# Cross-attention set-up: a shorter first wait on weights, first loads and first k pieces on ScalarE's queue, output bias formed later

### What is the reference?

```python
# six blocks, each: x = layernorm(x + block(x)); x and ctx are 128 x 64 x 128 (8192 tokens of 128)
def _L0_xattn_ref(q, k, v, Wq, bq, Wk, bk, Wv, bv, Wo, bo):   # q = x, k = v = ctx_1024
    H = 16; HD = 8
    qh = (q @ Wq + bq).reshape(B, Tq, H, HD)
    kh = (k @ Wk + bk).reshape(B, Tk, H, HD)
    vh = (v @ Wv + bv).reshape(B, Tk, H, HD)
    logits = jnp.einsum('bqhd,bkhd->bhqk', qh, kh) / sqrt(HD)
    logits = jnp.where(causal, logits, -jnp.inf)              # not in the second layer
    attn = jax.nn.softmax(logits, axis=-1)
    out = jnp.einsum('bhqk,bkhd->bqhd', attn, vh).reshape(B, Tq, D)
    return out @ Wo + bo
x = _layernorm(x + L0_attn(x)); x = _layernorm(x + L0_xattn(x, ctx_1024, ctx_1024)); x = _layernorm(x + L0_ffn(x))
x = _layernorm(x + L1_attn(x)); x = _layernorm(x + L1_xattn(x, ctx_1024, ctx_1024)); x = _layernorm(x + L1_ffn(x))
```

### What was edited?

SyncE loads the q and k weights and their biases under one semaphore, and those of v and the output under another. ScalarE issues the first loads of x and ctx in the set-up block. VectorE waits for the four q and k loads alone. The products with the bias of v and the output bias leave the set-up block and stand after group 0's v, in the memory of `av_ps`, with the first scores behind them. The three k pieces of group 0 are issued by ScalarE after k's low part and before v is evacuated, in place of SyncE behind the 12 q pieces.

```diff
             def _(sp):
-                for dst, name in ((wq, "Wq"), (wk, "Wk"), (wv, "Wv"), (wo, "Wo")):
+                for n, name in enumerate(("bq", "bk")):
+                    sp.dma_start(rows[0:1, n, :], w[name].rearrange("(a d) -> a d", a=1)).then_inc(w_loaded, DMA)
+                for dst, name in ((wq, "Wq"), (wk, "Wk")):
                     sp.dma_start(dst[:, :], w[name]).then_inc(w_loaded, DMA)
-                for n, name in enumerate(("bq", "bk", "bv", "bo")):
-                    sp.dma_start(rows[0:1, n, :], w[name].rearrange("(a d) -> a d", a=1)).then_inc(w_loaded, DMA)
+                for dst, name in ((wv, "Wv"), (wo, "Wo")):
+                    sp.dma_start(dst[:, :], w[name]).then_inc(w_late, DMA)
+                for n, name in enumerate(("bv", "bo")):
+                    sp.dma_start(rows[0:1, 2 + n, :], w[name].rearrange("(a d) -> a d", a=1)).then_inc(w_late, DMA)
                 for qd in range(4):
                     src = w["Wo"][32 * qd:32 * qd + 32, :].rearrange("(j d) o -> d j o", d=HD)
-                    sp.dma_start(wo_p[32 * qd:32 * qd + 32, :], src).then_inc(w_loaded, DMA)
+                    sp.dma_start(wo_p[32 * qd:32 * qd + 32, :], src).then_inc(w_late, DMA)
+
+            @block.scalar
+            def _(act):
                 for u in range(2):
-                    load(nc.sync, u, u)
-                sp.wait_ge(w_loaded, 12 * DMA)
+                    load(nc.scalar, u, u)
...
-                dve.wait_ge(w_loaded, 12 * DMA)
+                dve.wait_ge(w_loaded, 4 * DMA)
...
                 nc.vector.tensor_copy(bcol[:, :], proj[0][:, 0:2]).then_inc(b_ready, 1)
-                nc.vector.tensor_copy(bv_w[:, :], proj[0][:, 128:256]).then_inc(b_ready, 1)
-                dve.wait_ge(w_cols, 2)
-                nc.vector.tensor_copy(bo_all[:, :], proj[1][:, 0:128]).then_inc(b_ready, 1)
...
-                nc.tensor.matmul(proj[0][:, 128:256], rows[0:1, 2, :], c.ones_row[0:1, :],
-                                 start=True, stop=True).then_inc(w_cols, 1)
-                pe.wait_ge(b_ready, 2)
-                nc.tensor.matmul(proj[1][:, 0:128], bv_w[:, :], wo[:, :], start=True, stop=False)
-                nc.tensor.matmul(proj[1][:, 0:128], c.ones_row[0:1, :], rows[0:1, 3, :],
-                                 start=False, stop=True).then_inc(w_cols, 1)
...
             place_q(0, 0, 0)
-            place_k(0, 0, 0)
             run_groups(sp, group)
...
+            pool.wait_ge(b_ready, 3)
             run_groups(pool, group)
...
-            for r in (X_T, Q, C_T, K, V):
+            for r in (X_T, Q, C_T, K):
                 for h in range(2):
                     evacuate(0, 0, 0, r, h)
+            act.wait_ge(k_lo_ok, 2)
+            for part, src in enumerate(PARTS[1]):
+                act.dma_start(k_st[32 * part:32 * part + 32, 0, :, :], src[:, :]).then_inc(k_placed[0], DMA)
+            for h in range(2):
+                evacuate(0, 0, 0, V, h)
             run_groups(act, group)
...
+            dve.wait_ge(w_cols, 2)
+            nc.vector.tensor_copy(bv_w[:, :], av_ps[:, 0:2, :].rearrange("p a q -> p (a q)")).then_inc(b_ready, 1)
+            dve.wait_ge(w_cols, 3)
+            nc.vector.tensor_copy(bo_all[:, :], av_ps[:, 2:4, :].rearrange("p a q -> p (a q)")).then_inc(b_ready, 1)
             row_max(0, 0)
...
-            for r in (X_T, Q, C_T, K, V):
+            for r in (X_T, Q, C_T, K):
                 for h in range(2):
                     prepare(0, 0, 0, r, h)
+            pe.wait_ge(w_late, 8 * DMA)
+            for h in range(2):
+                prepare(0, 0, 0, V, h)
...
+            nc.tensor.matmul(bv_cols, rows[0:1, 2, :], c.ones_row[0:1, :], start=True, stop=True).then_inc(w_cols, 1)
+            pe.wait_ge(b_ready, 2)
+            nc.tensor.matmul(bo_rows, bv_w[:, :], wo[:, :], start=True, stop=False)
+            nc.tensor.matmul(bo_rows, c.ones_row[0:1, :], rows[0:1, 3, :], start=False, stop=True).then_inc(w_cols, 1)
+            pe.wait_ge(b_ready, 3)
             scores(0, 0, 0, 0)
```

More of the change, by code:

```diff
@@ L240, in cross_attention @@
         w_loaded, w_ready, w_cols, b_ready = sem("w_loaded"), sem("w_ready"), sem("w_cols"), sem("b_ready")
+        w_late = sem("w_late")
         cleared, cleared1 = sem("cleared"), sem("cleared1")
@@ L318, in _ @@
                 for n in range(2):
-                    nc.tensor.matmul(proj[0][:, n:n + 1], rows_p[0:1, n, :], c.ones_row[0:1, 0:1], start=True, stop=True)
-                nc.tensor.matmul(proj[0][:, 128:256], rows[0:1, 2, :], c.ones_row[0:1, :],
-                                 start=True, stop=True).then_inc(w_cols, 1)
-                pe.wait_ge(b_ready, 2)
-                nc.tensor.matmul(proj[1][:, 0:128], bv_w[:, :], wo[:, :], start=True, stop=False)
-                nc.tensor.matmul(proj[1][:, 0:128], c.ones_row[0:1, :], rows[0:1, 3, :],
-                                 start=False, stop=True).then_inc(w_cols, 1)
+                    ins = nc.tensor.matmul(proj[0][:, n:n + 1], rows_p[0:1, n, :], c.ones_row[0:1, 0:1],
+                                           start=True, stop=True)
+                ins.then_inc(w_cols, 1)
         block = ctx.enter_context(nc.Block())
@@ L746, in group @@
                         project_o(n - 1, r - OUT, after_v=not is_last(n))
-            for r in (X_T, Q, C_T, K, V):
+            for r in (X_T, Q, C_T, K):
                 for h in range(2):
                     prepare(0, 0, 0, r, h)
+            pe.wait_ge(w_late, 8 * DMA)
+            for h in range(2):
+                prepare(0, 0, 0, V, h)
+            bv_cols = av_ps[:, 0:2, :].rearrange("p a q -> p (a q)")
+            bo_rows = av_ps[:, 2:4, :].rearrange("p a q -> p (a q)")
+            nc.tensor.matmul(bv_cols, rows[0:1, 2, :], c.ones_row[0:1, :], start=True, stop=True).then_inc(w_cols, 1)
[3 more added lines that the diff above has]
+            pe.wait_ge(b_ready, 3)
             scores(0, 0, 0, 0)
```

### Where does the old version spend its time?

How to read it: one execution, slowest core, us unless ns; L and a number is a source line. 1 busy time by engine, 2 the same in 40 slices (tenths; PEclk the granted TensorE clock), 3 DMA queues, 4 the chain that set the end, 5 groups by cost and what they waited for, 6 DMA issues and landing times. The chain is left out here.

```text
span 1802.2 us, 43054 instructions
## 1 busy us (share of the span) xinstructions
PE 1351.5 (75%) x16284; PEld 950.8 (53%) x16469; DVE 1106.6 (61%) x2895; ACT 686.9 (38%) x1042; POOL 530.7 (29%) x571
## 2 busy tenths in 40 slices
PE   2898468878846463599999899999466777645997
PEld 1666334545526452357766666676334545423665
DVE  5888536677756832256666566665436777754775
ACT  1333146555521020144444444444146556522331
POOL 4577600243253112000221022021200342241665
PEclk9999779999975555699999999999779999976998
DMA  1122335455534501220221221120235555422221
GB/s 47 48 79 72 84 79 125 113 147 153 110 100 126 167 12 56 59 58 21 67 61 39 48 60 43 32 60 13 57 84 117 144 143 137 113 87 65 87 88 59
DMA packets 204946, 146.78 MB, mean 81 GB/s; under 512 B 18724, under 2 KB 177667, under 8 KB 204772
## 3 DMA queue, kind: packets, MB, share of 16 engines
q1 hardware_dynamic: 162660, 122.45, 27.1%
q10 hardware_dynamic: 41600, 20.97, 4.1%
q0 software_dynamic: 512, 0.85, 0.2%
HBM read 70.51 MB, written 26.74 MB: 54 GB/s over the span
## 5 line engine op out<-in xcount | busy, mean ns | idle before, releaser
L538 DVE TRANSPOSE_TENSOR_REDUCE l_xattn_mt<-l_xattn_score 128x32 f32<-128x1024 f32 x128 | 159.0, 1242 | 102.1 <-PE l_xattn_score L692 100.7
L479 ACT ACTIVATE l_xattn_prob<-l_xattn_score 128x1024 f32<-128x1024 f32 x128 | 131.0, 1024 | 183.9 <-PE l_xattn_score L707 183.9
L1995 ACT ACTIVATE l_attn_oT<-l_attn_o_turned 128x512 f32<-128x512 f32 x128 | 76.1, 594 | 164.6 <-PE l_attn_o_turned L2251 164.6
L2262 PE MATMUL l_attn_extra<-l_attn_wo,l_attn_oT 128*128 128x128 f32 x1024 | 129.2, 279 | 2.5 <-ACT l_attn_oT L1995 1.9
L2262 PEld LDWEIGHTS l_attn_extra<-l_attn_wo,l_attn_oT 128*128 128x128 f32 x1024 | 120.3, 192 | 13.4 <-issue 8.1
L2058 DVE TRANSPOSE_TENSOR_REDUCE l_attn_mt<-l_attn_score 128x32 f32<-128x1024 f32 x64 | 80.0, 1250 | 73.6 <-PE l_attn_score L2196 73.6
L1940 POOL TENSOR_SCALAR l_attn_var_eps<-l_attn_mv 128x8 f32<-128x8 f32 x8 | 2.0, 250 | 404.4 <-DVE l_attn_mv L2109 404.4
L692 PE MATMUL l_xattn_score<-q_st,k_st 128*64 128x256 f16 x1024 | 86.8, 295 | 34.4 <-DMA k_st<-l_xattn_k_lo 25.1
L415 POOL TENSOR_SCALAR l_xattn_var_eps<-l_xattn_mv 128x8 f32<-128x8 f32 x16 | 9.8, 610 | 321.2 <-DVE l_xattn_mv L584 321.2
L2004 ACT ACTIVATE l_attn_prob<-l_attn_score 128x1024 f32<-128x1024 f32 x64 | 65.6, 1024 | 96.6 <-PE l_attn_score L2213 96.6
L549 DVE TENSOR_TENSOR l_xattn_lower<-l_xattn_mc,neg_own 64x1024 bf16<-64x1024 bf16 x128 | 96.8, 756 | 4.4
(11 more groups left out here) (358 smaller groups left out, 3273.0 us busy)
## 6 DMA issues: line engine op xcount, KB each, us to landing
q_st<-l_xattn_q_hi SPq DMA_DIRECT2D x128, 64.0 KB
k_st<-l_xattn_k_hi SPq DMA_DIRECT2D x32, 256.0 KB, 5.4
l_xattn_num<-l_xattn_av SPq DMA_DIRECT2D x32, 256.0 KB, 6.1
l_xattn_x_res<-after_l_attn ACTq DMA_DIRECT2D x16, 512.0 KB, 4.0
l_xattn_rec<-l_xattn_recs SPq DMA_DIRECT2D x64, 128.0 KB
after_l_xattn<-l_xattn_y SPq DMA_DIRECT2D x16, 512.0 KB, 6.8
l_ffn_x<-after_l_xattn SPq DMA_DIRECT2D x32, 256.0 KB, 2.8
l_xattn_x<-after_l_attn ACTq DMA_DIRECT2D x12, 512.0 KB, 4.5
```

The lines of the kernel that those rows point to most:

```text
L479: nc.scalar.activation(prob[:, t2, :], score[t2][:, :, :].rearrange("p a c -> p (a c)"), ACT.Exp)\
L538: nc.vector.tensor_reduce(mt[:, :], score[t2][:, :, :].rearrange("p a (c q) -> p (a c) q", q=32), AX.X, ALU.max, apply_transpose=True).the ...
L1995: nc.scalar.activation(oT[:, :, :].rearrange("p (h c) q -> p h c q", h=2)[:, :, 2 * k:2 * k + 2, :], o_turned[:, :].rearrange("p (h c q) - ...
L2262: ins = nc.tensor.matmul(y_ps, oT[:, m, :], wo[:, m, :], start=(m == 0), stop=(m == WO_CHUNKS - 1))
```

### How long did it take before?

| what | us |
|---|---|
| median of 3 runs (lowest to highest) | 1808.29 (1806.16 to 1816.42) |
| the profiled execution's own time | 1803.87 |
| its span | 1802.2 |
| first layer: first weight load issued | 212.40 |
| first layer: first x load issued | 218.44 |
| first layer: first transposes of x | 226.75 |
| first layer: first q piece issued | 233.85 |
| first layer: first score matmul of the group | 250.41 |
| second layer: first weight load issued | 1293.21 |
| second layer: first transposes of x | 1307.57 |
| second layer: first k piece issued | 1322.21 |
| second layer: first score matmul | 1330.38 |

### Did it help?

Run time went down by 0.5%.

The changed kernel takes 1799.17 us, median of 13 runs (1791.07 to 1806.45), beside 1810.86 us for the kernel before (1802.67 to 1816.42, 13 runs). The medians are 11.7 us apart. The ratio of the two sets of runs is 0.995, with a 95% interval of 0.9929 to 0.9971, which is 9 us faster, between 5.3 and 12.9. The ratio stands on the prediction's line of 0.5% between a faster kernel and about the same one. The profiled execution has a span of 1793.9 us, 8.3 us under the one before.

What follows compares the result with a forecast made beforehand. No engine was taken as busy for long: group 0 of each cross-attention layer is a serial chain. 2.6 + 3.0 - 0.6 = 5 us a layer, some 10 in two, 1808.3 - 10 = 1798 us, range 1792 to 1805.

Steps and rivals of the forecast that it cites:

- the prediction's line of 0.5%: Whole kernel: faster by over 0.5% was given chance 0.56, within 0.5% 0.39, slower 0.05.
- The bias products are worth 2.6 us a layer: Set-up between bias-column copy and transposes of x: without v-bias product and output bias, transposes start near 224.1, not 226.75.
- The shorter wait for weights and the earlier x are worth nothing: Set-up start: VectorE's memsets, not the loads, hold wq's permutation, and the transposes follow the barrier; gain 0.
- The k pieces on ScalarE's queue are worth 3.0 us a layer: After k's low part: 4.0 us of standing behind q's pieces goes, 1 us is given back, 3 us gained.
- the 1 us of the estimate: Group 0's k pieces share the DMA engines with the second half of q's pieces; 1 us given back.
- The prediction's way to a slower kernel: Group 0: q and k pieces interleave badly, x and ctx delay q and k weights past memsets; 1812 us, slower 0.05.
- More of the chain runs at 1.2 GHz, 0.6 us a layer: Set-up chain on TensorE: if the clock rises at the same moment as now, 0.6 us per layer is lost.
- the 8.6 us from first k issue to scores: Kernel before, group 0: time read from first issue of the k pieces to the scores, 8.6 us.

### Why was the prediction right, and which step was off?

**The outcome.** Forecast were 1798 us and a gain of 10 us; measured were 1799.17 us and a ratio of 0.995 (0.9929 to 0.9971), that is 9 us, between 5.3 and 12.9. **The main cause is that the products for the output bias left the set-up block.** With these alone moved, and all loads and waits as before, the transposes of x stood 11.63 us after the layer's first load and not 14.35, in both layers, and the kernel took 1802.59 us, ratio 0.9966 (0.9948 to 0.9984).

**"The bias products are worth 2.6 us a layer" held:** 2.72 and 2.74 us. One product stood just ahead of the copy of the bias columns (0.62 us), the others between that copy and the barrier (2.10 us), where TensorE could not begin on x. The forecast had taken the whole 2.58 us from copy to transposes as gone and nothing ahead of it; 0.48 us of it stay, so the size came out partly by two misses that offset each other. Behind v the products run while the first scores wait for DMA, and cost nothing there: with the products alone moved, first k issue to first scores took 8.16 and 8.14 us, beside 8.18 and 8.14.

**"The shorter wait for weights and the earlier x are worth nothing" held.** VectorE permutes wq 9.22 or 9.23 us after the first load in every kernel here, 0.03 us after its last memset. With x issued 6.04 us after the first load or together with it, the transposes came at 11.63 us.

**"The k pieces on ScalarE's queue are worth 3.0 us a layer" was mis-sized.** From the end of k's low part to the first scores the changed kernel is 0.86 us shorter in the first layer and 1.25 in the second. The k pieces taken back alone to SyncE cost 0.86 and 0.83 us, the k pieces moved alone gained 1.03 and 1.49, so they are worth about 1 us a layer. Before, they were issued 3.98 and 4.64 us after k's low part, now 0.03 and 0.04 us after it. But from their issue to the first scores it now takes 11.27 and 11.49 us, where it took 8.18 and 8.14. So 3.1 and 3.4 us were given back and not the 1 us of the estimate. The first scores had waited for the last k piece and now wait for the last q piece. That it is mainly q's traffic was shown by cutting q's last six pieces from 64 KB to 2 KB: the stretch from k's low part to the scores fell from 11.30 to 8.99 us in the first layer and from 11.53 to 9.10 in the second. The remaining 0.8 and 0.9 us of what was given back are not explained by a run. The prediction had named this sharing of the DMA engines, but its 1 us was worked out from no row. With both queues at work the engines move 127 GB/s at a share of 1.06 for 5.5 us, as much as the k pieces had moved alone before (127 GB/s at 1.07). In that time the k pieces get 0.57 MB of it and q's pieces 0.13, and 0.20 MB of q come after. The prediction's way to a slower kernel, in which q's last piece lands last, thus came about in part: it did land last, but 11.3 and 11.5 us after k's low part, where the scores had started after 12.2 and 12.8.

The Trainium skill, "DMA: Bandwidth & Descriptors", section "Issuing engines are not separate DMA queues", says that DMAs started by different engines run on the same 16 DMA engines and interleave, and that a second issuer saves only the issuing. The traces agree that the two queues share: with both at work the rate stayed at 127 GB/s, and 4 us of earlier issue became about 1 us.

The Trainium skill's "SBUF — State Buffer", section "Door 1: The DMA port swizzle", says that a transfer to partitions 0 to 31 or 0 to 63 reaches only half of the SBUF ports. Each k piece is written to 32 partitions. While k pieces moved the rate was 127 GB/s, beside 290 GB/s while x and ctx were loaded to 128 partitions in the kernel before. The two differ in their source too (SBUF and DRAM), and no run here changes the partitions alone.

**"More of the chain runs at 1.2 GHz, 0.6 us a layer" did not show.** From the transposes to k's low part, the four layers of the two kernels that keep the bias products in the set-up took 11.09, 10.00, 10.50 and 10.61 us, mean 10.55. The eight of the four kernels without them, whose transposes come 2.7 us earlier, took 10.12, 11.15, 11.16, 9.97, 11.15, 11.16, 11.16 and 9.93 us, mean 10.73. The means differ by 0.2 us and the spread is 1.2. With so few values (the standard error of the difference is an estimated 0.3 us) neither nothing nor the forecast 0.6 is excluded. That the stretch goes with the clock is plain: in the 8 us from the transposes on, the granted clock was 0.79 to 0.82 in the layers that took 9.93 to 10.12 us, 0.74 and 0.73 in those of 10.50 and 10.61, and 0.62 to 0.67 in those of 11.09 to 11.16. Four of the six executions have a layer of the first and one of the last kind, in either order. Between the kernel before and the changed one the stretch moved by -0.97 us in the first layer and +1.15 in the second, which nearly cancel.

The Trainium skill's "TensorE: Matmul & The Clock Gate", Part 1, says that the number of slow matmuls at the start varies between runs of the same kernel. No two executions of one kernel are compared here, but the two layers of one execution already differ like that: the same twelve matmuls had a granted clock of 0.68 in the first and 0.50 in the second.

**The sum.** Per layer 2.7 + 1.05 + 0 = 3.8 us, 7.5 in two layers, where 5 a layer and 10 in all were forecast. The measured 9 us is nearer to the forecast than its parts are, and the interval of 5.3 to 12.9 us holds both. That 1799.17 came so near to 1798 is partly luck: the k pieces were put 2 us a layer too high and the clock's 0.6 us did not show, which offset in part, and the forecast started from a median of 1808.29 us in 3 runs, where 13 runs gave 1810.86. A row was also misread: the 8.6 us from first k issue to scores came from a score matmul whose predecessor was missing in the records. The weight load ahead of it, at 250.00, gives 8.2. This enters no term of the sum.

### What carries over to other kernels?

In a set-up that ends in a barrier, look for work whose result is needed much later and move it to where its engine waits for DMA; this was worth 2.7 us each time. Before a wait is narrowed or a load issued earlier, see what ends just ahead of the work that it releases: here it was a memset. Work that leaves one DMA queue for another gains the time in line only as far as the engines are free: compare the DMA share of the stretch that it moves into, and ask which transfer will then be last.

### What did the hardware show that was not expected?

- A 64 KB q piece took 7.5 us from its issue (238.30) to the scores that it released (245.82), with 768 KB of k pieces on another queue beside it. Before, without them, the q pieces moved about as fast as they were issued, at 102 to 106 GB/s and a DMA share of 0.33 to 0.35 from 237.80 to 242.00. With both queues loaded, from 236.50 to 242.00, k's queue moved 0.57 MB in 318 packets and q's 0.13 MB in 80. What sets this ratio of 4 wasn't isolated; that q's second half costs 2.3 to 2.4 us was shown.
- With q's traffic cut the DMA share from 242.00 to 243.80 is 0.00, and the scores start at 243.75: over 1.7 us pass between the last traffic and the release that it gives.
- Issuing was slower where both queues were in use: two k pieces took 1.60 us on ScalarE's queue beside q's, and 1.26 us on SyncE's behind them, and one q piece took 1.07 us (at 237.19) where others take 0.60. Whether ScalarE or the other queue is the cause wasn't separated.
- In code that is the same in all six kernels, the stretch between the two cross-attention set-ups scattered by 6.5 us and the one behind them by 7.4 us.
